# W1 of two experts loaded late instead of parked in DRAM, and three low parts made by GpSimd

**Profile.** The page is one execution under the profiler, slowest core; times in us unless marked ns, Lnnn a source line. Parts: engine busy times, 40 slices in busy tenths (PEclk is TensorE's granted clock), DMA queues, the critical chain, the costliest instruction groups (busy, mean ns, idle before and its releaser), DMA issues.

```text
span 766.5 us, 18177 instructions
## 1 busy us (share of the span) xinstructions
PE 729.3 (95%) x5534; PEld 695.8 (91%) x5535; DVE 562.4 (73%) x1429; ACT 416.6 (54%) x837; POOL 291.1 (38%) x452
## 2 busy tenths in 40 slices
PE   7889899999999999999999999789999999999994
PEld 6788899999999999999999998669988988898994
DVE  3678567787777878778788888967777666666662
ACT  4467656676665766667566665634343343434331
POOL 6245600023040505141251444555656444344444
PEclk9999999999999999999999999999999999999997
DMA  9100202211010111120121422844456554454443
GB/s 302 57 15 29 70 29 83 83 56 44 29 42 24 55 49 36 50 70 29 48 86 36 183 80 83 251 150 76 81 97 129 103 83 72 69 83 74 77 66 40
DMA packets 48302, 59.79 MB, mean 78 GB/s; under 512 B 4960, under 2 KB 41568, under 8 KB 47968
## 3 DMA queue, kind: packets, MB, share of 16 engines
q1 hardware_dynamic: 32752, 37.26, 15.8%
q0 software_dynamic: 14656, 21.00, 14.8%
q10 hardware_dynamic: 816, 0.53, 0.2%
HBM read 32.53 MB, written 26.25 MB: 77 GB/s over the span
## 4 chain that ended last, share of the span: by engine, by line
PE 82%; DVE 8%; issue 3%; ACT 3%; POOL 2%; DMA 0%; DVEq 0%; POOLq 0%; SPq 0%; ACTq 0%
PE ps L542 51%; PE ps L649 8%; PE ps L653 7%; PE ps L651 7%; PE ps L774 4%; PE ps L612 2%; DVE pair_max L1082 1%; DVE ring_lo L1037 1%; DVE ring L1108 1%; POOL xg_rows L1553 1%; PE ps L559 1%; PE ps L626 0%; PE ps L685 0%; DMA start<-in_L_attn_Wk 0%; DVE x L1123 0%
## 5 line engine op out<-in xcount | busy, mean ns | idle before, releaser
L649 PE MATMUL ps<-v_hi,p_hi 128*128 128x266 f32 x528 | 155.3, 294 | 9.4 <-DVE ring_lo L1037 7.6
L1593 POOL DMA_INDIRECT out<-y_sb,xf x71 | 110.7, 1559 | 122.9 <-ACT y_sb L999 58.2
L542 PE MATMUL ps<-q_hi,xt_hi 128*128 128x256 f32 (+1 forms) x544 | 154.8, 284 | 0.0
L542 PE MATMUL ps<-q_lo,xt_hi 128*128 128x256 f32 (+1 forms) x544 | 154.6, 284 | 0.0
L542 PE MATMUL ps<-q_hi,xt_lo 128*128 128x256 f32 (+1 forms) x544 | 154.5, 284 | 0.0
L653 PE MATMUL ps<-v_hi,ring_lo 128*128 128x266 f32 x528 | 151.8, 288 | 0.0
L651 PE MATMUL ps<-v_lo,p_hi 128*128 128x264 f32 x528 | 151.2, 286 | 0.0
L1037 DVE TENSOR_TENSOR ring_lo<-ring,p_hi 128x512 fp32r<-128x512 f32 (+1 forms) x136 | 91.1, 670 | 42.7 <-ACT p_hi L892 42.5
L876 ACT COPY ring<-ps 128x512 f32<-128x512 f32 (+1 forms) x136 | 78.1, 574 | 72.3 <-PE ps L542 72.3
L649 PEld LDWEIGHTS ps<-v_hi,p_hi 128*128 128x128 f32 x528 | 100.5, 190 | 11.9 <-DVE ring_lo L1037 8.9
L542 PEld LDWEIGHTS ps<-q_lo,xt_hi 128*128 128x128 f32 x544 | 104.8, 193 | 0.0
(11 more groups left out here) (209 smaller groups left out, 1672.2 us busy)
## 6 DMA issues: line engine op xcount, KB each, us to landing
xf<-xg_rows SPq DMA_DIRECT2D x71, 130.0 KB, 2.4
w_lo<-in_L_ffn_W SPq DMA_DIRECT2D x16, 512.0 KB, 3.8
x<-in_L_attn_in_features SPq DMA_DIRECT2D x16, 256.0 KB, 2.8
out<-x SPq DMA_DIRECT2D x16, 256.0 KB, 2.3
ring<-in_L_attn_in_features SPq DMA_DIRECT2D x14, 256.0 KB, 6.7
b_sb<-in_L_ffn_b SPq DMA_DIRECT2D x1, 2048.0 KB, 8.6
out<-y_sb,xf POOLq DMA_INDIRECT x71, 3.8
xg_rows<-start POOLq DMA_DIRECT2D x1, 1040.0 KB, 5.9
```

Source lines behind the costliest of these rows:

```text
L542: ins = nc.tensor.matmul(dst, a, b, start=start and k == 0, stop=stop and k == n - 1, skip_group_check=not check)
L649: nc.tensor.matmul(ps_o[k][:, j], hi, v_hi[:, kt], start=i == 0 and n == 0, stop=False, skip_group_check=True)
L1593: G.indirect_dma_start(out=out, out_offset=bass.IndirectOffsetOnAxis(ap=xf[:, u, C_TOK:C_TOK + 1].bitcast(U32), axis=0), in_=y_sb[:, u], i ...
```

**Old kernel.**

| | us |
|---|---|
| median of 3 runs (lowest, highest) | 766.02 (765.07, 770.14) |
| profiled execution, its own time | 768.28 |
| its span in the trace | 766.5 |
| TensorE busy in the span | 729.3 (95%) |
| VectorE busy | 562.4 (73%) |
| ScalarE busy | 416.6 (54%) |
| GpSimd busy | 291.1 (38%) |

**Task.**

```python
def _L0_attn_ref(in_features, Wq, Wk, Wv, Wo):       # S=4096, D=256, one head
    Q = x @ Wq.T; K = x @ Wk.T; V = x @ Wv.T
    scores = jnp.einsum('bqd,bkd->bqk', Q, K) * scale
    scores = jnp.where(causal, scores, -jnp.inf)
    attn = jax.nn.softmax(scores, axis=-1)
    return jnp.einsum('bqk,bkd->bqd', attn, V) @ Wo.T

def _L0_ffn_ref(input, Wg, W1, b1, W2, b2):          # E=8 experts, H=512, top 2
    probs = jax.nn.softmax(jnp.einsum('bsd,de->bse', input, Wg), axis=-1)
    top_vals, top_idx = jax.lax.top_k(probs, TOP_K)
    ...
    h = jax.nn.relu(jnp.einsum('ebsd,edh->ebsh', xm, W1) + b1[:, None, None, :])
    y = jnp.einsum('ebsh,ehd->ebsd', h, W2) + b2[:, None, None, :]
    return jnp.sum(y * jnp.moveaxis(scores, -1, 0)[..., None], axis=0)

x = x + _L0_attn_ref(_layernorm(x), ...)
x = x + _L0_ffn_ref(_layernorm(x), ...)
```

**Patch.** All eight W1 loads now go to the expert's own place when it is free, in the order 7, 6, ..., 0; those of experts 1 and 0 come at steps 148 and 150. ScalarE makes each high part three steps after the load's step, as before. VectorE makes the low parts of the first five; GpSimd makes those of the last three (experts 2, 1, 0, at steps 140, 151 and 153), each behind its other work of that step apart from the row scatter of the last one. Stores to and fetches from DRAM are gone with their semaphores.

```diff
-def weight_jobs(steps, apart):
-    jobs = [(e, E - 1, steps[E - 1] + n * apart) for n, e in enumerate((0, 1, E - 1))]
-    return jobs + [(e, e, steps[e]) for e in reversed(range(PARKED, E - 1))]
-PARKED = 2
-W1_JOBS, W2_JOBS = weight_jobs(W1_FREE, 8), [(e, e, W2_FREE[e]) for e in reversed(range(E))]
+W1_JOBS, W2_JOBS = ([(e, e, free[e]) for e in reversed(range(E))] for free in (W1_FREE, W2_FREE))
+W1_POOL = 3
...
             def load_w1(n):
...
-                if 0 < n <= PARKED:
-                    sp.wait_ge(w1_parked[n - 1], 32)
...
-            def park_w1(n):
-                e, place, _ = W1_JOBS[n]
-                sp.wait_ge(w1_done, n + 1)
-                for part, parts in zip((w1_hi, w1_lo), w1_parts):
-                    sp.dma_start(parts[e].bitcast(F32)..., part[:, :, place].bitcast(F32)).then_inc(w1_parked[e], 16)
...
             pe.wait_ge(w1_done, E)
-            for e in range(PARKED):
-                pe.wait_ge(w1_back[e], 32)
             up(0, 0, expert(words, 0))
...
-                for n in at_step(W1_STEP, s - W1_WAIT):
+                for n in at_step(W1_STEP[:E - W1_POOL], s - W1_WAIT):
                     w1_low(n)                                   # VectorE
...
-            def fetch_w1(e):
-                pool.wait_ge(scores_ps, W_LAST[e] + 1)
-                pool.wait_ge(w1_parked[e], 32)
-                for part, parts in zip((w1_hi, w1_lo), w1_parts):
-                    pool.dma_start(part[:, :, e], parts[e]...).then_inc(w1_back[e], 16)
+            def w1_low(n):                                      # GpSimd
+                e, place, _ = W1_JOBS[n]
+                pool.wait_ge(w1_hi_done, n + 1)
+                pool.wait_ge(w1_done, n)
+                apart(pool)
+                G.tensor_tensor(w1_lo[:, :, place], w1_lo[:, :, place].bitcast(F32), w1_hi[:, :, place].bitcast(F32),
+                                ALU.subtract).then_inc(w1_done, 1)
             for s in range(END):
-                for e in at_step(W1_FREE[:PARKED], s):
-                    fetch_w1(e)
...
+                for n in range(E - W1_POOL, E):
+                    if s == W1_STEP[n] + W1_WAIT:
+                        w1_low(n)
                 if s == L_STEP[-1]:
                     scatter(NP2 - 4)
```

More of the change, by code:

```diff
@@ L170, in moe_block @@
     xg = nc.dram_tensor("xg_rows", (ZERO_TILE + SPARE * P, ROW), F32, kind="Internal").ap()
-    w1_parts = [nc.dram_tensor(f"w1_{n}_parts", (PARKED, P, 4 * D), F32R, kind="Internal").ap() for n in ("hi", "lo")]
     x_tiles = x[0].rearrange("(n p) d -> p n d", p=P)
@@ L342, in moe_block @@
         pads_ready, padded = sem("pads_ready"), sem("padded")
-        w1_parked, w1_back = ([sem(f"{n}{e}") for e in range(PARKED)] for n in ("w1_parked", "w1_back"))
         w1_loaded = [sem(f"w1_loaded{e}") for e in range(E)]
@@ L443, in load_w2 @@
                              w2[e].rearrange("(c p) n -> p c n", p=P)).then_inc(w2_loaded[n], 16)
-            def park_w1(n):
-                e, place, _ = W1_JOBS[n]
-                sp.wait_ge(w1_done, n + 1)
-                for part, parts in zip((w1_hi, w1_lo), w1_parts):
-                    sp.dma_start(parts[e].bitcast(F32).rearrange("p (c n) -> p c n", c=DC), part[:, :, place].bitcast(F32)
-                                 ).then_inc(w1_parked[e], 16)
             def count_add(u, rounds):
@@ L476, in _ @@
                     load_w2(n)
-                for n in at_step(W1_STEP[:PARKED], s - W1_WAIT - 2):
-                    park_w1(n)
                 if s == PV_STEP[B1_AFTER]:
@@ L1561, in scatter @@
                         scatter_rows(b, k, c)
-            def fetch_w1(e):
-                pool.wait_ge(scores_ps, W_LAST[e] + 1)
-                pool.wait_ge(w1_parked[e], 32)
-                for part, parts in zip((w1_hi, w1_lo), w1_parts):
-                    pool.dma_start(part[:, :, e], parts[e].rearrange("p (c n) -> p c n", c=DC)).then_inc(w1_back[e], 16)
+            def w1_low(n):
[5 more added lines that the diff above has]
+                                ALU.subtract).then_inc(w1_done, 1)
             for s in range(END):
-                for e in at_step(W1_FREE[:PARKED], s):
-                    fetch_w1(e)
                 for b in at_step(STAT_STEP, s):
```

**Forecast.** TensorE bounds 130 to 160 us; a chain through VectorE, GpSimd and ScalarE sets the pace from 470 to 500 us. Terms +1 + 0.8 - 0.3, about +1.5 us on 766.0, gave 767.5 us, between 764.5 and 771.

**Outcome.** New time over old: 1.0039, so close to no change.

The changed kernel takes 769.90 us (median; 767.92 to 772.30), the kernel before 766.45 us beside it (764.26 to 770.14). The ratio is 1.0039, 95% interval 1.0022 to 1.0056: 3.45 us by the medians, 3.0 us or 0.4% by the ratio, a small difference but a clear one. The execution profiled for the changed kernel took 772.3 us, its highest, so its positions are compared with the kernel before only as differences.

The account below looks back on a forecast made before the run.

Parts of the forecast that it names:

- The early removals give nothing: From 130 to 160 us, removed ScalarE copies, VectorE subtractions and parking transfers had slack beside a full TensorE: no gain.
- The fetches from DRAM vanish, but no matmul waits for them: From 470 to 500 us, 2 MB of DRAM fetches leave a busy stretch; no matmul waits for them.
- the rival that the forecast named: At the switch, less fetch traffic speeds other transfers, GpSimd's subtractions stay hidden, the stretch closes by 2 us: 764.0 us.
- The two ScalarE copies: From 470 to 500 us, two weight copies are added on ScalarE; most of them fit into its gaps.
- A GpSimd subtraction takes 2 to 3 us: Each added 128x1024 GpSimd subtraction takes 2 to 3 us, estimated from a memset of 2080 elements in 1.8 us.
- The hold costs 1 us for expert 1: Near 488 to 490.5 us, the subtraction just fits GpSimd's wait but holds up VectorE's ring_lo: 1 us lost.
- Another 0.5 to 1 us for expert 0: GpSimd's subtraction from 495.4 ends at 497.5 to 498.5, TensorE wants it at 498.35; with ring_lo disturbed, 0.5 to 1 us.
- At most 0.5 us won at expert 2: The early subtraction for expert 2 leaves VectorE, where TensorE idles 0.9 us in 30: at most 0.5 us won.

**Why the prediction was right, and which term was too small.**

The prediction was 767.5 us, 1.5 us slower, on the ground that long GpSimd subtractions hold up VectorE in the last steps of the attention stage. The measured change is +3.45 us (766.45 to 769.90 us, ratio 1.0039, 1.0022 to 1.0056). The way and the mechanism were right and the time is in the range, but the size forecast was less than half of the measured one.

**The main cause.** Three 128x1024 subtractions with both inputs in SBUF were given to GpSimd, 2.34 to 2.41 us each. While one runs, VectorE's own subtraction `ring_lo`, which also has both inputs in SBUF, stands: 2.41 us in place of 0.68 for expert 1, 1.94 in place of 0.69 for expert 0, both where VectorE sets the pace. In the traces these two places account for 1.72 and 1.25 us, 3.0 us together. This was shown by three runs beside a fourth that left the long instructions in place (with filler matmuls on TensorE) and kept the loss, 770.71 us (1.0041, 1.0020 to 1.0063). With these two GpSimd subtractions cut to 4 elements the kernel took 766.23 us (ratio 0.9987, 0.9969 to 1.0005); with all low parts on VectorE 766.90 us (0.9999, 0.9987 to 1.0012); with GpSimd's work kept but cut into four instructions each, 767.15 us (1.0000, 0.9988 to 1.0012). In the last of the three only the length of one GpSimd instruction differs from the slower kernel. The Trainium skill says the same, in "SBUF — State Buffer", section "Who interferes with whom": VectorE's second SBUF input comes through a read interface that it shares with GpSimd, and whichever starts first keeps it for the whole instruction. The traces agree: `ring_lo` ended 0.55 to 0.56 us after GpSimd's subtraction at all three places.

**"The early removals give nothing."** Right. From 130 to 160 us TensorE is busy 30 of 30 us before and after, while VectorE goes from 21.89 to 20.81 us and ScalarE from 18.67 to 17.42 us.

**"The fetches from DRAM vanish, but no matmul waits for them."** Nothing speaks against it: with the two late subtractions cut to 4 elements the fetches are gone too, the DMA share from 470 to 500 us is 0.61 in place of 0.72, and the time, 766.23 us, is not clearly below that of before (0.9969 to 1.0005). So the rival that the forecast named, a gain to 764.0 us by less traffic, did not come; it also lay outside the forecast's own range, which began at 764.5. The two ScalarE copies went into gaps for the most part, as supposed; in the kernel with all low parts on VectorE they are there, and the time is that of before.

**"A GpSimd subtraction takes 2 to 3 us."** Right, 2.37 us. "GPSIMD Engine Reference" of the Trainium skill, section "Elementwise — side-by-side cycle accounting", gives about 2.6 cycles per element; at the 1.2 GHz of its specifications that would be 2.2 us here, an estimate, and the trace has 2.34 to 2.41.

**"The hold costs 1 us for expert 1."** Here the sum failed. The subtraction does fit into GpSimd's own wait, but this is no measure of its price: a hold lasts as long as is left of GpSimd's instruction when VectorE comes, and VectorE came 0.5 us into it. The kernel's lag behind the one before grew by 1.72 us, from 0.35 to 2.07.

**"Another 0.5 to 1 us for expert 0, since TensorE wants the weights at 498.35."** The weights were not waited for: they were ready at 499.80 us, and TensorE came to them at 503.48. Here too it was the hold, 1.25 us, so the price was mis-sized only a little (0.5 to 1 us forecast), and of its two grounds, late weights and a held `ring_lo`, only the second was at work. The wait that was forecast does show where the hold is gone: with the subtractions cut into four instructions each TensorE stood 0.81 us ahead of its first expert matmul, which came 0.30 us after the last piece had ended.

**What the sum didn't have.** TensorE's wait of 3.10 us ahead of the values at 490.95 us was followed by a granted clock of 0.53 from 490 to 494 us and 0.62 from 494 to 498 us, so most of that stretch ran at the lower of its two levels, 1.2 GHz; the kernel before had 1.00 there. In the stretches at the lower clock the lag grew by 0.46 us between the two holds and by 1.5 us from the last `ring_lo` to the second tile of the next stage; the twelve value matmuls at 500.41 took 2.78 us in place of 1.59. The forecast had no term for any of this. It is no proof that the clock is a second cause: with filler matmuls in the gaps the clock stayed at 1.00 through 502 us and the time was 770.71 us (1.0041, 1.0020 to 1.0063). In the one trace of that kernel a longer hold (2.40 us in place of 1.94 for expert 0) and a load of input rows that took 5.1 us (3.0 in the changed kernel, which did not wait for it) used up the gain. And the clock also fell to 0.50 for 2 us in the kernels with all low parts on VectorE and with the four-piece subtractions, which lost nothing in time.

**"At most 0.5 us won at expert 2."** Right in the sum: the lag went from 0.72 to 0.28 us there. Expert 2's subtraction held `ring_lo` longest of all (2.56 us), but TensorE was given matmuls of queries and scores meanwhile, and the lag of 1.39 us was gone one unit later.

What stays open is what the lower clock costs in the whole time. In the changed kernel's trace the 1.5 us go with it, but the run that restored it was no faster. Open too is why 1.3 us of the lag of 5.3 come back by the end, and how far the kernel with all low parts on VectorE owes its time to luck: it was 1.86 us behind at the second tile and 0.16 at the fourth, where its clock stayed at 1.00 and that of the kernel before fell to 0.50 (510 to 512 us).

**What to carry to other kernels.**

Before work goes from VectorE to GpSimd, look at what VectorE runs meanwhile: a two-input elementwise instruction on GpSimd with its inputs in SBUF stopped VectorE's `ring_lo`, also with two inputs in SBUF, until it ended, and it cost VectorE 1.7 us to be spared 1.2 us. If GpSimd must do it, cut the work into short instructions (128x256 in place of 128x1024 took the loss to nothing that could be measured), and look whether its result, ready later, is now waited for; or put it where TensorE has matmuls queued that don't need VectorE. And a lower clock in the slow stretch is not yet its price: fill the gap once and see whether the end moves.

**What the runs showed of the hardware that was not expected.**

- Not every VectorE instruction is held. During expert 0's GpSimd subtraction `fx_lo`, with one input in PSUM, took its usual 0.42 us at 497.89, and the reduction of `q_max` from PSUM 0.39 us during expert 2's; right behind each came a `ring_lo` with both inputs in SBUF, which lasted 1.94 and 2.56 us. One instruction with a single input in SBUF leaves a question: in the kernel with the four-piece subtractions `den`, a 128x2 addition, took 0.59 us in place of 0.16 and ended at 499.17, with GpSimd's last piece (499.15). It also took 0.41 us once in the changed kernel, at 570.51, where GpSimd had no subtraction, so the cause is not shown.
- Cutting is paid by both engines: four pieces of 128x256 took GpSimd 3.47 and 3.82 us in place of 2.37, with VectorE's instructions in between, and VectorE's were lengthened by up to 0.54 us each. TensorE waited 0.81 us ahead of the first expert matmul, where GpSimd's last piece had ended late; even so the kernel's time was that of before (1.0000, 0.9988 to 1.0012).
